# Attention and FFN on one core: another order of the prob times V groups, and the output product in split float32r

**Trace summary.** One profiled execution on the slowest core, in us unless ns is written; L12 is line 12 of the kernel. 1 busy time (PEld: TensorE's weight loads), 2 busy tenths in 40 slices (PEclk: granted clock), 3 DMA queues, 4 the chain that ended last, 5 costly groups with the idle time before them and its releaser, 6 DMA issues.

```text
span 541.3 us, 21371 instructions
## 1 busy us (share of the span) xinstructions
PE 520.1 (96%) x9002; PEld 406.7 (75%) x9002; DVE 394.8 (73%) x1237; ACT 294.3 (54%) x848; POOL 183.2 (34%) x240
## 2 busy tenths in 40 slices
PE   6998998999999999999999999999999999999965
PEld 6876786778787778777777878777877777777844
DVE  6597767695958687776869595868777686859574
ACT  3867537374654736372737465463637282746451
POOL 4898014133241515142313324151514142322231
PEclk9997999999999999999999999999999999999999
DMA  8910734080807162452618080716244351700002
GB/s 286 387 52 2 311 137 205 27 329 2 346 10 311 45 242 113 145 211 94 262 27 330 3 352 3 314 42 252 103 183 173 109 246 56 299 4 11 2 2 79
DMA packets 18287, 82.65 MB, mean 153 GB/s; under 512 B 3728, under 2 KB 7056, under 8 KB 9744
## 3 DMA queue, kind: packets, MB, share of 16 engines
q1 hardware_dynamic: 18192, 81.29, 38.3%
HBM read 80.24 MB, written 1.05 MB: 150 GB/s over the span
## 4 chain that ended last, share of the span: by engine, by line
PE 88%; DVE 8%; issue 2%; ACT 1%; DMA 1%; POOL 0%; DVEq 0%; POOLq 0%
PE bank L455 25%; PE bank L473 12%; PE bank L609 11%; PE bank L639 11%; PE bank L494 7%; PE bank L599 6%; PE bank L575 3%; PE bank L629 3%; DVE turned_o L1127 2%; PE bank L464 2%; PE bank L660 2%; PE bank L621 2%; PE bank L666 1%; PE bank L528 1%; PE bank L546 1%
## 5 line engine op out<-in xcount | busy, mean ns | idle before, releaser
L408 POOL TENSOR_TENSOR prob_pad<-prob_pad,rloc 128x384 f32<-128x384 f32 (+1 forms) x128 | 99.8, 801 | 294.4 <-DVE rloc L1116 293.2
L827 ACT ACTIVATE prob_pad<-s_neg,ncol 128x192 f32<-128x192 f32 (+1 forms) x256 | 112.1, 440 | 47.4 <-DVE ncol L1045 46.0
L1045 DVE CUSTOM_DVE_ANT_0 s_neg<-bank,mask_l 128x192 f32<-128x192 f32 (+1 forms) x256 | 74.4, 346 | 19.8 <-PE bank L494 18.1
L987 DVE TENSOR_TENSOR kvb<-bank,pos_T 64x512 f32<-64x512 f32 x120 | 82.4, 687 | 2.8
L455 PE MATMUL bank<-xr_h,pw_h 128*128 128x512 f32 x192 | 79.7, 415 | 0.4 <-POOL pw_l L326 0.4
L1122 DVE TENSOR_TENSOR acc<-acc,bank 128x512 f32<-128x512 f32 x64 | 44.0, 688 | 49.3 <-PE bank L639 49.3
L455 PE MATMUL bank<-xr_l,pw_h 128*128 128x512 f32 x192 | 75.3, 392 | 0.0
L455 PE MATMUL bank<-xr_h,pw_l 128*128 128x512 f32 x192 | 74.8, 390 | 0.0
L473 PEld LDWEIGHTS bank<-conv_w,kvb 128*32 128x32 f32 x4096 | 61.3, 111 | 16.8 <-issue 15.8
L473 PE MATMUL bank<-conv_w,kvb 128*32 128x64 f32 x4096 | 72.0, 222 | 1.7 <-issue 1.6
L843 ACT COPY turned_o<-bank 128x512 f32<-128x512 f32 (+1 forms) x112 | 57.6, 560 | 17.6 <-PE bank L609 12.3
(11 more groups left out here) (159 smaller groups left out, 850.7 us busy)
## 6 DMA issues: line engine op xcount, KB each, us to landing
conv_w<-in_conv_dram SPq DMA_DIRECT2D x64, 1024.0 KB, 9.2
proj_w<-in_proj_dram SPq DMA_DIRECT2D x16, 384.0 KB, 3.3
raw<-in_w_dram SPq DMA_DIRECT2D x2, 1024.0 KB, 7.9
out_w<-in_L_attn_w_out_dram SPq DMA_DIRECT2D x16, 128.0 KB, 2.1
acc<-in_x_dram SPq DMA_DIRECT2D x4, 256.0 KB, 3.5
out_dram<-acc SPq DMA_DIRECT2D x4, 256.0 KB, 2.2
pos_T<-in_pos_dram SPq DMA_DIRECT2D x1, 960.0 KB, 20.0
conv_b<-in_bias_dram SPq DMA_DIRECT2D x16, 16.0 KB, 12.1
```

What stands on the lines that cost most here:

```text
L408: pool.tensor_tensor(out=prob[:, b % 4, :, lo:KW], in0=prob[:, b % 4, :, lo:KW], in1=rloc[:, b].unsqueeze(2).broadcast_to([P, 2, KW - lo]) ...
L827: act.activation(prob[:, b % 4, h, lo:KW], s_neg[:, b % 2, h, lo:KW], ACT.Exp, bias=ncol[:, b, h:h + 1], scale=-1.0, accum_out=lsum[:, b, ...
L987: dve.tensor_tensor(out=kvb[r, :, c:c + NB // 2], in0=ps[r, :].rearrange("p (n t) -> p t n", t=CBS), in1=pos, op=ALU.add).then_inc(bd2_rea ...
L1045: ins = dve.tensor_tensor_reduce(out=s_neg[:, b % 2, h, lo:KW], in0=p_sim[h][:, (b % 2) * 256 + lo:(b % 2) * 256 + KW], in1=mask_l[:, 1 if ...
```

**Timings so far.**

| | before |
|---|---|
| median of three runs | 546.61 us |
| profiled execution | 543.04 us, span 541.3 us |
| TensorE busy | 520.1 us (96%), 9002 records |
| TensorE weight loads | 406.7 us (75%) |
| VectorE / ScalarE / GpSimd busy | 394.8 / 294.3 / 183.2 us |
| chain that ended last | TensorE 88%, VectorE 8% |
| granted clock of TensorE | 0.994 of full speed, mean |

**Computes.**

```python
xn = layernorm(x)
h  = rms_norm(xn, rms_w)                       # 1024 x 256
q, k, v = split(h @ w_qkv, 3)                  # 32 heads of 64
# compressed keys and values: blocks of 64 tokens, contracted with kc_w, vc_w
comp  = softmax(mask(q @ ck.T)) @ cv           # 4 memory + 16 compressed keys
# local attention: blocks of 128 queries against their own and the previous block
sim   = where((dist >= 0) & (dist <= 128), q @ kk.T * SCALE, -max)
local = softmax(sim) @ vv
out   = (cw0 + cw1) * local + cw2 * comp       # gates: sigmoid(h @ w_comb + b_comb)
x     = x + out @ w_out + ffn(xn)              # w_out: 2048 x 256
```

**Change tried.**

- The turned probs get two buffers, one for even and one for odd steps. Their eviction now waits for the `pv` of two steps before.
- `pv(0)` and `pv(1)` stand next to each other, and so do `pv(2)` and `pv(3)`. `sims(p, s, 3)` moves ahead of `pv(0)`, `sims` of the next pair ahead of `comp_out(0)`. The convolution runs in three runs (0 to 16, 16 to 40, 40 to 64) where it had four.
- `comp_out(1)` comes before `pv(2)` and opens the bank's second half; `pv(2)` and `pv(3)` add to it.
- The output product is three float32r products in place of one float32 product: high times high, high times low, low times high. `w_out` is split on GpSimd, the output on ScalarE (`o_high`) and VectorE (`o_low`).
- VectorE evicts one bank of the turned probs in steps 2 and 3 (before: step 2 alone). Some orders on GpSimd, ScalarE and VectorE follow, and buffers of the early part share memory to make room.

```diff
-        turned_o = sb("turned_o", [P, 2, 2, 4 * P])
+        turned_pt = [sb(f"turned_pt{n}", [P, 2, 4 * P]) for n in range(2)]
+        o_h = sb("o_h", [P, 2, 4 * P], F32R)
+        o_l = sb("o_l", [P, 2, 4 * P], F32R)
+        ow_h = sb("ow_h", [P, DIM], F32R)
+        ow_l = sb("ow_l", [P, DIM], F32R)
...
-        FREE_EXP, FREE_PT, FREE_PV, FREE_BANK = 4, 4, 2, 1
+        FREE_EXP, FREE_PT, FREE_PV, FREE_BANK = 4, 4, 4, 1
@@ GpSimd, pair
                 scale(0)
                 scale(1)
+                pool.wait_ge(outw_in[s], (i + 1) * 16)
+                pool.wait_ge(filled[1], pr.p * (RING_PER_PAIR // 2) + RING0 // 2)
+                pool.tensor_copy(out=ow_h[:], in_=out_w[s][:]).then_inc(ow_split, 1)
+                pool.wait_ge(ow_split, pr.p * 2 + 1)
+                pool.tensor_tensor(out=ow_l[:], in0=out_w[s][:], in1=ow_h[:], op=ALU.subtract).then_inc(ow_split, 1)
                 scale(2)
                 scale(3)
-                if split: ... split_high(...)
                 scale(4)
                 scale(5)
+                (split_high of the next weights)
+                scale(6)
+                scale(7)
                 (split_low of the next weights)
-                scale(6)
-                scale(7)
@@ TensorE, y
-                            last = pe.matmul(ps[:, m * DIM:(m + 1) * DIM], o_T[:, half, c:c + P], out_w[s][:], start=True, stop=True)
+                            for n, (x, w) in enumerate(((o_h, ow_h), (o_h, ow_l), (o_l, ow_h))):
+                                last = pe.matmul(ps[:, m * DIM:(m + 1) * DIM], x[:, half, c:c + P], w[:], start=(n == 0), stop=(n == 2))
@@ TensorE, pair
                 turn_probs(1)
+                sims(p, s, 3)
                 pv(0)
-                sims(p, s, 3)
-                if prep:
-                    conv(nx, 16, 32)
                 pv(1)
                 comp_turn()
                 turn_probs(2)
                 if prep:
-                    conv(nx, 32, 48)
+                    sims(p + 1, nx, 0)
                 comp_out(0)
                 if prep:
-                    sims(p + 1, nx, 0)
-                pv(2)
+                    conv(nx, 16, 40)
                 turn_probs(3)
                 comp_out(1)
                 y(0)
                 y(1)
+                pv(2)
                 pv(3)
                 if prep:
-                    conv(nx, 48, CBS).then_inc(conv_done, 1)
+                    conv(nx, 40, CBS).then_inc(conv_done, 1)
                 y(2)
                 y(3)
@@ ScalarE, pair
+                def o_high(half):
+                    act.wait_ge(comp_done, p * 2 + half + 1)
+                    act.wait_ge(pv_done, p * T + (4 * half + 4 + FREE_PV))
+                    act.copy(o_h[:, half], p_o[:]).then_inc(oh_ready, 1)
...
                 turned(2)
+                o_high(0)
                 if prep:
                     exps(p + 1, 0)
                 turned(3)
                 if prep:
                     exps(p + 1, 1)
+                o_high(1)
@@ VectorE, pair
+                def o_low(half):
+                    dve.wait_ge(oh_ready, p * 2 + half + 1)
+                    dve.tensor_tensor(out=o_l[:, half], in0=p_o[:], in1=o_h[:, half], op=ALU.subtract).then_inc(o_evac, 1)
...
+                row_scale(4, 2)
                 if prep:
                     evac("t1")
-                row_scale(4, 2)
                 scores(p, 6)
                 scores(p, 7)
                 evac("c1")
-                turned_2()
+                turned_back(2)
                 row_scale(6, 2)
-                o_out(0)
                 if prep:
                     scores(p + 1, 0)
+                o_low(0)
+                if prep:
                     scores(p + 1, 1)
+                turned_back(3)
                 y_add(0)
                 y_add(1)
-                o_out(1)
+                o_low(1)
```

More of the change, by code:

```diff
@@ L97, in layer @@
             w2_T = sb("w2_T", [P, FT, DIM], F32R, at=early)
-        turned_o = sb("turned_o", [P, 2, 2, 4 * P])
-        prob_T = turned_o[:, 0].rearrange("p s (c b h n) -> p s c b h n", c=2, b=2, h=2)
-        o_T = turned_o[:, 1]
+        turned_pt = [sb(f"turned_pt{n}", [P, 2, 4 * P]) for n in range(2)]
+        prob_T = [x[:].rearrange("p s (c b h n) -> p s c b h n", c=2, b=2, h=2) for x in turned_pt]
+        o_h = sb("o_h", [P, 2, 4 * P], F32R)
+        o_l = sb("o_l", [P, 2, 4 * P], F32R)
+        with ExitStack() as early:
+            sig = sb("sig", [P, T, 3 * H], at=early)
+            wcomb = sb("wcomb", [P, KT, 3 * H], at=early)
+            wc_h = sb("wc_h", [P, KT, 3 * H], F32R, at=early)
+            wc_l = sb("wc_l", [P, KT, 3 * H], F32R, at=early)
+        ow_h = sb("ow_h", [P, DIM], F32R)
+        ow_l = sb("ow_l", [P, DIM], F32R)
         rinv = sb("rinv", [P, T, 2])
@@ L112, in layer @@
         c_g = sb("c_g", [P, T * 2])
-        keeps_w2_T_clear = sb("keeps_w2_T_clear", [P, 160])
         pc_T = sb("pc_T", [P, S], F32R)
@@ L129, in layer @@
         bc_r = sb("bc_r", [P, 3 * H])
-        wcomb = sb("wcomb", [P, KT, 3 * H])
-        wc_h = sb("wc_h", [P, KT, 3 * H], F32R)
-        wc_l = sb("wc_l", [P, KT, 3 * H], F32R)
         stat = sb("stat", [P, 8, T])
@@ L135, in layer @@
         unused = sb("unused", [P, 2])
-        sig = sb("sig", [P, T, 3 * H])
         xr = xc = xr_xn
@@ L195, in layer @@
         pv_done, o_evac = sem("pv_done"), sem("o_evac")
-        comp_done = sem("comp_done")
+        comp_done, oh_ready, ow_split = sem("comp_done"), sem("oh_ready"), sem("ow_split")
         step_begun, split_begun = sem("step_begun"), sem("split_begun")
         stored = sem("stored")
-        FREE_EXP, FREE_PT, FREE_PV, FREE_BANK = 4, 4, 2, 1
+        FREE_EXP, FREE_PT, FREE_PV, FREE_BANK = 4, 4, 4, 1
         def wait_filled(eng, k):
@@ L422, in pair @@
                 if split:
+                    pool.wait_ge(filled[1], pr.ordinal("q1"))
+                    split_high(s, i + 1, 0)
+                    split_high(s, i + 1, 1)
+                scale(6)
+                scale(7)
+                if split:
                     split_low(s, pr.p + 2, 0)
                     split_low(s, pr.p + 2, 1)
-                scale(6)
-                scale(7)
             for i in range(NP // 2 - 1):
@@ L609, in pv @@
                                 last = pe.matmul(p_o[64 * h:64 * h + 64, (b % 4) * P:(b % 4 + 1) * P].rearrange("p (s n) -> p s n", s=2),
-                                                 v_tok[s][:, b - 1 + c, 64 * h:64 * h + 64], prob_T[:, :, c, b % 2, h],
-                                                 start=(b == 0 or (b == 4 and c == 0)), stop=True, skip_group_check=True)
+                                                 v_tok[s][:, b - 1 + c, 64 * h:64 * h + 64], prob_T[step % 2][:, :, c, b % 2, h],
+                                                 start=(b == 0), stop=True, skip_group_check=True)
                         last.then_inc(pv_done, 1)
@@ L626, in comp_out @@
                 def comp_out(half):
-                    for b in range(2):
-                        pe.wait_ge(emptied[b], pr.ordinal(f"c{b}", PAIR_ITEMS if prep else LAST_ITEMS))
+                    if half == 0:
+                        for b in range(2):
+                            pe.wait_ge(emptied[b], pr.ordinal(f"c{b}", PAIR_ITEMS if prep else LAST_ITEMS))
+                    else:
+                        pe.wait_ge(o_evac, p * 2 + (1 + FREE_BANK))
                     pe.matmul(p_o[:].rearrange("p (b s n) -> p b s n", b=4, s=2), cv_bd[:],
                               pc_T[:].rearrange("p (s b n) -> p b s n", s=2, b=T)[:, 4 * half:4 * half + 4],
-                              start=False, stop=True, skip_group_check=True).then_inc(comp_done, 1)
+                              start=(half == 1), stop=(half == 0), skip_group_check=True).then_inc(comp_done, 1)
                 def y(j):
@@ L638, in f @@
                             c = (2 * (j % 2) + m) * P
-                            last = pe.matmul(ps[:, m * DIM:(m + 1) * DIM], o_T[:, half, c:c + P], out_w[s][:], start=True, stop=True)
+                            for n, (x, w) in enumerate(((o_h, ow_h), (o_h, ow_l), (o_l, ow_h))):
+                                last = pe.matmul(ps[:, m * DIM:(m + 1) * DIM], x[:, half, c:c + P], w[:], start=(n == 0), stop=(n == 2))
                         return last
                     pe.wait_ge(o_evac, p * 2 + (half + 1 + FREE_BANK))
-                    pe.wait_ge(outw_in[s], (i + 1) * 16)
+                    pe.wait_ge(ow_split, p * 2 + 2)
                     item(f"y{j}", f)
@@ L839, in turned @@
                     act.wait_ge(pt_done, p * T + (2 * step + 2 + FREE_PT))
-                    act.wait_ge(pv_done, p * T + (2 * step + FREE_PV))
+                    act.wait_ge(pv_done, p * T + (2 * step - 2 + FREE_PV))
                     lo = 0 if step else 128
-                    for sub in range(1 if step == 2 else 2):
```

(14 more changed lines are left out.)

**Outcome.** New time over old: 0.9734, so faster.

| | before | changed |
|---|---|---|
| median | 545.88 us (545.1 to 546.67, 4 runs) | 531.32 us (530.72 to 532.19, 4 runs) |
| ratio, 95% interval | | 0.9734 [0.9711, 0.9758] |
| profiled execution | 543.04 us, span 541.3 us | 531.07 us, span 529.3 us |
| TensorE busy, records | 520.1 us, 9002 | 508.0 us, 9130 |
| weight loads | 406.7 us | 411.5 us |

The kernel became 14.6 us faster by the medians and 12.0 us by the two spans. The difference lies in the runs of before: the profiled one took 543.04 us, the timed ones 545.1 to 546.67. Beside the later experiments before took 543.36 us (541.82 to 546.64, 15 runs) and 543.33 us (542.86 to 544.89, 7 runs), while the changed kernel took 531.14 us when it was timed again: ratio 0.9781 [0.9758, 0.9805], or 12.2 us. The traces explain 12.0 us; for the other 2.6 us there is no trace.

What follows compares the result with a forecast made beforehand. TensorE was taken to bound the kernel, busy 520.1 of 541.3 us. 15 pairs times (0.6 product + 0.5 joins - 0.5 waits) gave 9 to 10 us, so from 546.6 to 537 us, between 530 and 543.

Steps and rivals of the forecast that it cites:

- both sources of the gain: On TensorE: the split output product, 0.6 us less per pair, and fewer joins between kinds of group, about 0.5 us less.
- The product: Output product: three float32r products for each float32 one, two runs per pair from about 3.8 to 3.1-3.2 us, 0.6 us less.
- The joins: TensorE's changes of group kind: 16 runs of one kind become 13, gaps 0.17 to 0.33 us, about 0.5 us less per pair.
- no wait on another engine in the middle pairs: TensorE in the middle pairs: goes from group to group with no wait that another engine ends.
- The waits: Output's second half and last turn of probs: added waits, taken as 0.5 us per pair for both.
- the output's longer chain: Second output half: ScalarE copy (about 0.57 us) then VectorE subtraction (0.69 us) under 1.4 us of convolution; wait 0.1 to 0.4 us.
- the earlier last turn of probs: Last turn of probs, now earlier: may wait for GpSimd by as much as the output chain's 0.1 to 0.4 us.
- The last pair: Last pair: no convolution covers the longer output chain, so it gives back about what it gains.
- The slower side: Exps, evictions and scales lag the denser order; each pair waits 1.5 us in three places, 552 us; chance of slower 0.07.
- The rival that the second buffer of turned probs is itself the gain: Experiments' rival, evictions of turned probs: the freed wait is the gain, 538 to 542 us with buffers alone; no chance given.

**Why the prediction was right, and where its sum was off.**

The forecast was 537 us, from a gain of 9 to 10 us; measured were 531.3 us and a gain of 14.6 us, 12.2 us when both kernels were timed on another occasion. The direction and both sources of the gain were right, and the time fell inside the range of 530 to 543 us, near its low end.

**The main cause** is that TensorE works almost without a wait in the middle pairs, so that its own sequence is the time, and one pair of this sequence became 0.92 us shorter: 29.16 to 28.24 us. Two thirds of that are the output product, as three float32r products in place of one float32 product. With the float32 product put back alone, and all copies, subtractions and waits kept, a pair took 28.84 us and the kernel 540.0 us instead of 531.1. The rest is the order of the groups: that kernel is still 3.4 us faster than before (540.0 against 543.4 us, ratio 0.9931 [0.9904, 0.9958]), though it carries the new copy, subtraction and splits.

**The product: right.** Forecast were 0.6 us per pair, from three float32r products of 256 columns every 0.12 us in place of one float32 product whose run of four takes 1.8 to 1.9 us. The two runs took 1.82 + 1.92 us before and 1.51 + 1.63 us after, 0.60 us less. The Trainium skill, "FP8 and Floating Point Precision", section "TensorE Precision Notes", states that true FP32 takes four passes through the array. The trace agrees roughly: a float32 product took 0.45 us (1.82 / 4) and a float32r one 0.12 us, a factor of 3.8. So three explicit passes are cheaper than the built-in four, by the pass that is left out.

**The joins: the size right, in part by luck.** Forecast were 0.5 us per pair, for three fewer changes of kind, from gaps of 0.17 to 0.33 us each, and no wait on another engine in the middle pairs. Three fewer changes gave 0.39 us, 0.31 at prob times V and 0.08 at the convolution, about 0.13 us each. Another 0.16 us came at the scores, and there a wait went away that the forecast had said was not there: in each of the 16 pairs of before, the weight load of the third prob times V waited for VectorE's copy of the output (7.5 us of such waits in all). Together this is 0.55 us.

**The waits: the mis-sized term.** The prediction took 0.5 us per pair for the output's longer chain and the earlier last turn of probs. It measured 0.2 us: 0.17 us in the last turn, whose second block waits for GpSimd's scaling, and some 0.05 us at `y(2)`, the output product of the second half. ScalarE's copy and VectorE's subtraction end at 329.89 us, just when the convolution run in front of `y(2)` ends. Over 15 pairs this is about 4 us of gain that the sum left out.

**The last pair: off by the clock.** It was said to give back about what it gains. It got longer, from 26.2 to 28.0 us, measured from its first product to the end of the span. In the first profile about 1.5 us of that lie in a stretch where the granted clock was 0.50, that is 1.2 GHz: `y(0)` and `y(1)`, the output product of the first half, took 2.44 us there and 1.51 in a middle pair, and from the start of the last prob times V to the copy behind it passed 2.68 us against 2.07. Before it TensorE had been busy for 1.98 of 4 us. Less these 1.5 us the pair would take about 26.5 us, which is near the forecast; this is an estimate from the two profiles. The forecast had no term for the clock. The uncovered chain did give back what the product gains: `y(2)` waited 1.47 us for the subtraction, where before it had waited 0.86 us for the copy. The Trainium skill, "TensorE: Matmul & The Clock Gate", section "What's actually happening", says that the clock has two levels, half and full, set by how busy the engine has been; the rows here show 0.50 and 1.00 and mixtures of the two over a stretch. With twelve products added in two of the pair's waits, the clock was at full in `y(0)` and `y(1)`, but at half for a stretch ahead of the added products, and the kernel took 530.7 against 531.1 us, which is no shown difference. What fixes the place of the fall is open: in the same profile of the changed kernel the clock stayed at full behind an earlier stretch in which TensorE was busy for only 1.60 of 4 us (505 to 509 us).

The sum with measured terms: the 15 distances between pairs became 14.3 us shorter in all, the last pair 1.8 us longer, and the first pair began 0.5 us later (75.26 and 75.74 us), which makes 12.0 us, the difference of the spans (541.3 to 529.3). The other 2.6 us of the first comparison are in the runs of before, which took 545.1 to 546.7 us there and mostly 542.8 to 545.0 us later, while the changed kernel kept to 530.7 to 532.8.

**The slower side** that was named (other engines cannot follow the denser order, 552 us) did not come about in the new order, but a loss of that size is real for the split without the new order, by the output's copy and subtraction and not by exps or scales: with the order of before kept and the product split, the kernel took 554.1 us. The third prob times V waited 0.70 us in a pair and `y(2)` 0.44 us, both for VectorE's subtraction. So the gain of 0.6 us per pair does not hold in any order: with the split product the old order took 554.1 us and the new one 531.1. In the new order the first half's copy and subtraction run under a convolution run, and their bank is not asked for until 24 steps of convolution and a turn of probs later. How much the new order gives with the float32 product and one copy was not measured. The rival that the second buffer of turned probs is itself the gain fell: with the two buffers alone the kernel took 543.9 us, ratio 1.0 [0.9983, 1.0018].

**What to carry to other kernels.**

Where TensorE runs without waits, price a change by the distance between starts: one float32 product of 256 columns took 0.45 us here and three float32r products 0.36 us, and each join of two kinds of groups that went away gave some 0.1 to 0.2 us. Look at the waits of the weight loads too: the one that the forecast missed stood there in every pair. A split adds a copy and a subtraction in series behind the result, and that chain needs work of its own length in front of the next use of the same bank; without it the kernel with the faster product was 2% slower than before (554.1 against 543.4 us). So change the order and the form together, and read each wait from the start and end times rather than adding a flat allowance.

**What was not expected of the hardware.**

- In the last pair, where TensorE works about two thirds of the time, the granted clock fell to half in most of the profiles and at different places: from about 518 us in one profile of the changed kernel, over 505 to 513 us and again from 517 us in another, from 525 to 527.5 us with the two buffers alone in the old order, not at all in the profile of before (1.00 in every stretch from 513 to 538 us). A part of the difference between two single profiles can be this.
- One execution of the kernel with twelve added products took 1,645 us in place of 530 us, TensorE's records some two to three times as long with the granted clock shown as 1.00, and VectorE's busy time the same within 1% (407.0 and 404.0 us). It was not seen in any other run, and its cause is open.
- The time of the unchanged kernel differed by 2.5 us in the median between two occasions (545.88 and 543.36 us), that of the changed one by 0.2 us. The two slowest of the 15 runs of before beside the experiments (546.64 and 544.99 us) had a mean granted clock of 0.984, the other 13 had 0.987 to 0.997; the clocks of the first four are not on record.
